# Relation-order positions of a four-layer graph network, computed in the second layer's stage

### What is the reference?

```python
edge_index = jnp.stack([src, dst])
h = relu(layernorm(x)); x = x + L0(h, W, a, base_w, spline_w, edge_index)   # attention, then a spline network
h = relu(layernorm(x)); x = x + L1(h, src, dst, W, b)                       # mean of neighbours
h = relu(layernorm(x)); x = x + L2(h, src, dst, edge_type_8, edge_weight, ...)  # two relational convolutions
h = relu(layernorm(x)); x = x + L3(h, edge_index, edge_type_4, ...)         # one attention for each of 4 relations

# L1
neigh = segment_sum(feature[src], dst); degs = segment_sum(1, dst)
out = relu(concatenate([feature, neigh / maximum(degs, 1)]) @ W + b)
# L3, for each relation r: softmax over the edges of type r into a node, weighted sum of (x @ W[r])[src]
```

### What does the change do?

`posA` and its tables are no longer made in `prepare`/`p0`. The bucket key is kept (`keyA`), and VectorE works in `dense_mean`: the count and the offsets before its first copy, the choice and half of the sum after it, the rest in the first three turns. TensorE does the two small products between its first and its second sum. The 0/1 array is fp16 there. `weights` of the mean stage lies in `m.rows`, and the loads of the next weights wait for the last table. The scatter's 17 rounds are dealt 0, 6, 5, 6 to the attention, mean, first and second relational stage.

```diff
-            project(m, nc, "p0", ..., then_vector=lambda v: positions(v, 1, 0), then_tensor=lambda pe: bucket_ends(pe, 1, 0))
+            project(m, nc, "p0", ...)
...
-            dense_attention(..., slab_in, lambda pool: scatter_a.run(pool, m.posA, m.rec_inA, 0, 5))
+            dense_attention(..., slab_in)
...
         dense_mean(m, nc, counts, relation_weights(0),
-                   lambda pool: scatter_a.run(pool, m.posA, m.rec_inA, 5, 11))
+                   lambda pool: scatter_a.run(pool, m.posA, m.rec_inA, 0, 6))
...
-                scatter_a.run(pool, m.posA, m.rec_inA, 11, 15)
+                scatter_a.run(pool, m.posA, m.rec_inA, 6, 11)
...
-                scatter_a.run(pool, m.posA, m.rec_inA, 15)
+                scatter_a.run(pool, m.posA, m.rec_inA, 11)
                 scatter_a.load(pool, m.ra)
```

In `dense_mean`:

```diff
-        weights = m.region[:, 0:2 * KC * D].rearrange("p (k d) -> p k d", d=D)
+        weights = m.rows[:, :, :]
@@ sync
+                sp.wait_ge(mapped, 1)
                 for dst, src in next_weights[:2]:
                     sp.dma_start(dst, src).then_inc(next_in, 16)
@@ gpsimd
+                pool.iota(iota_b ...); pool.iota(iota_c ...); pool.affine_select(out=tri ...)
+                pool.wait_ge(placed, 1)
                 beside(pool)
@@ tensor
                 sums(0)
+                pe.wait_ge(totals, 1)
+                pe.wait_ge(made, 3)
+                pe.matmul(m.ps[0:EP, 6, 0:NBA], tri[0:EP, 0:EP], row_tot[:, :], start=True, stop=True)
+                pe.matmul(m.ps[:, 7, 0:NBA], m.ones[0:EP, :], row_tot[:, :], start=True, stop=True).then_inc(ends_set, 1)
                 sums(1)
@@ vector
+                count_up()       # compare -> ind (fp16), scan -> cum, row_tot .then_inc(totals)
+                begin_at()       # waits ends_set; chunk starts, emptyA, cum += off
                 v.wait_ge(loaded, 32)
                 copy_hT(0)
+                choose()                 # cum *= ind
+                place(0, EC // 2)        # pos = sum over buckets, first half of the columns
                 for t in range(T):
                     if t + 1 < T:
                         copy_hT(t + 1)
...
+                    if t == 0:
+                        place(EC // 2, EC)
+                        hand_over()      # posA .then_inc(placed)
+                    elif t == 1:
+                        compare()        # [1, 208 x 40]
+                    elif t == 2:
+                        name_buckets()   # sum, accA, maxA, lastA, firstA .then_inc(mapped)
```

More of the change, by code:

```diff
@@ L199, in prepare @@
         counting = m.region[:, 2 * NBA * EC:2 * NBA * EC + NP]
-        posus = {0: m.posA, 2: m.posC}
+        posus = {2: m.posC}
         iota_b, iota_c = sb(P, [NBA]), sb(1, [NCA])
@@ L244, in positions @@
             link(v.tensor_copy(nchunk[:, 0:nb], nchunk_i[:, 0:nb]))
-            if o == 0:
-                link(v.tensor_scalar(m.emptyA[:, :], nchunk[:, 0:nb], 0.0, -MARK, ALU.is_equal, ALU.mult))
             link(v.tensor_tensor_scan(end_chunk[:, 0:nb], nchunk[:, 0:nb],
@@ L268, in positions @@
             link(v.tensor_scalar(cnt[:, 0:nch], cnt[:, 0:nch], float(nb - 1), None, ALU.min))
[L269 to L280, removed]
+            link(v.tensor_scalar(m.accC[:, :], cnt[:, 0:nch], float(AW), None, ALU.mult))
+            link(v.tensor_scalar(m.slotC[:, :], cnt[:, 0:nch], float(WINDOW), None, ALU.mult))
+            link(v.tensor_copy(m.place_chunk[:, :], tmp_i[:, 0, :]))
+            link(v.tensor_copy(m.place_lane[:, :], tmp_i[:, 1, :]))
         with nc.Block() as block:
@@ L341, in _ @@
                 link(v.tensor_scalar(tmp_i[:, 0, :], dst, 7, None, ALU.arith_shift_right))
-                link(v.scalar_tensor_tensor(out=key[:, 0, :], in0=tmp_i[:, 0, :], scalar=float(R4), in1=ty4,
+                link(v.scalar_tensor_tensor(out=m.keyA[:, :], in0=tmp_i[:, 0, :], scalar=float(R4), in1=ty4,
                                             op0=ALU.mult, op1=ALU.add))
@@ L353, in _ @@
                 positions(v, 0, 2)
-    return positions, bucket_ends
 def normalise_setup(m, v, ch, stats, mv, rstd, nbias, root_asked, root_done):
@@ L801, in _, with dense_attention @@
                     last.then_inc(closed, 1)
-def dense_attention(m, nc, st, counts, slabs, slab_in, beside):
+def dense_attention(m, nc, st, counts, slabs, slab_in):
     FIRST = 7
@@ L849, in _ @@
                     sp.wait_ge(stored[b], 16 * (T // 2))
-            @block.gpsimd
-            def _(pool):
-                beside(pool)
             @block.vector
@@ L977, in dense_mean @@
         bias = m.stage[:, 2, :]
-        weights = m.region[:, 0:2 * KC * D].rearrange("p (k d) -> p k d", d=D)
+        weights = m.rows[:, :, :]
+        iota_b, iota_c, tri = sb("iota_b", [P, NBA]), sb("iota_c", [1, NCA]), sb("tri", [P, P])
+        row_end, row_tot, off = sb("row_end", [EP, NBA]), sb("row_tot", [EP, NBA]), sb("off", [EP, NBA])
+        nchunk, nchunk_i, end_chunk = sb("nchunk", [P, NBA]), sb("nchunk_i", [P, NBA], I32), sb("end_chunk", [P, NBA])
+        cnt, pos, tmp_i = sb("cnt", [1, NCA]), sb("pos", [EP, EC]), sb("tmp_i", [EP, 2, EC], I32)
+        cum = m.region[0:EP, 0:NBA * EC]
+        ind = m.region[0:EP, NBA * EC:NBA * EC * 3 // 2].bitcast(F16)
+        mapw = m.region[0:1, 0:NCA * NBA].rearrange("p (c b) -> p c b", b=NBA)
+        cube = lambda a: a.rearrange("p (b c) -> p b c", b=NBA)
+        made, totals, ends_set, placed, mapped = (sem(n) for n in ("made", "totals", "ends_set", "placed", "mapped"))
         root_asked, root_done, norm_set, deg_set = (sem(n) for n in ("root_asked", "root_done", "norm_set", "deg_set"))
@@ L1000, in _ @@
             def _(pool):
+                pool.iota(iota_b[:, :], [[1, NBA]], base=0, channel_multiplier=0,
+                          allow_small_or_imprecise_dtypes=True).then_inc(made, 1)
+                pool.iota(iota_c[:, :], [[1, NCA]], base=0, channel_multiplier=0,
+                          allow_small_or_imprecise_dtypes=True).then_inc(made, 1)
+                pool.affine_select(out=tri[:, :], in_=m.ones[:, :], compare_op=ALU.is_gt, fill=0.0,
+                                   base=0, pattern=[[1, P]], channel_multiplier=-1).then_inc(made, 1)
+                pool.wait_ge(placed, 1)
                 beside(pool)
@@ L1062, in _, with count_up @@
                 v.tensor_copy(m.ix_src8[:, :], m.rc[:, :, A_SRC8])
+                link = ch.link
+                def count_up():
+                    v.wait_ge(made, 3)
+                    link(v.tensor_tensor(cube(ind), m.keyA[:, :].unsqueeze(1).broadcast_to([EP, NBA, EC]),
+                                         iota_b[0:EP, :].unsqueeze(2).broadcast_to([EP, NBA, EC]), op=ALU.is_equal))
+                    link(v.tensor_tensor_scan(cum, ind, m.zeros[0:EP, 0:1].broadcast_to([EP, NBA * EC]), 0.0, ALU.add, ALU.add))
+                    link(v.tensor_copy(row_end[:, :], cube(cum)[:, :, EC - 1]))
+                    link(v.tensor_copy(row_tot[:, 0:1], row_end[:, 0:1]))
+                    v.tensor_tensor(row_tot[:, 1:NBA], row_end[:, 1:NBA], row_end[:, 0:NBA - 1],
+                                    op=ALU.subtract).then_inc(totals, 1)
@@ new lines, in begin_at @@
+                def begin_at():
+                    v.wait_ge(ends_set, 1)
+                    link(v.tensor_scalar(nchunk[:, :], m.ps[:, 7, 0:NBA], 127.0, None, ALU.add))
+                    link(v.tensor_copy(nchunk_i[:, :], nchunk[:, :]))
+                    link(v.tensor_scalar(nchunk_i[:, :], nchunk_i[:, :], 7, None, ALU.arith_shift_right))
+                    link(v.tensor_copy(nchunk[:, :], nchunk_i[:, :]))
+                    link(v.tensor_scalar(m.emptyA[:, :], nchunk[:, :], 0.0, -MARK, ALU.is_equal, ALU.mult))
+                    link(v.tensor_tensor_scan(end_chunk[:, :], nchunk[:, :],
+                                              m.zeros[:, 0:1].broadcast_to([P, NBA]), 0.0, ALU.add, ALU.add))
+                    link(v.tensor_tensor(nchunk[:, :], end_chunk[:, :], nchunk[:, :], op=ALU.subtract))
+                    link(v.tensor_scalar(off[:, :], nchunk[0:EP, :], float(P), -1.0, ALU.mult, ALU.add))
+                    link(v.tensor_tensor(off[:, :], off[:, :], m.ps[0:EP, 6, 0:NBA], op=ALU.add))
+                    link(v.tensor_tensor(off[:, 1:NBA], off[:, 1:NBA], row_end[:, 0:NBA - 1], op=ALU.subtract))
+                    link(v.tensor_tensor(cube(cum), cube(cum), off[:, :].unsqueeze(2).broadcast_to([EP, NBA, EC]), op=ALU.add))
@@ new lines, in choose, with place, hand_over @@
+                def choose():
+                    link(v.tensor_tensor(cum, cum, ind, op=ALU.mult))
+                def place(first, last):
+                    link(v.tensor_reduce(pos[:, first:last], cube(cum)[:, :, first:last].rearrange("p b c -> p c b"), AX.X, ALU.add))
+                def hand_over():
+                    link(v.tensor_copy(tmp_i[:, 0, :], pos[:, :]))
```

(29 more changed lines are left out.)

### What does the profiler show before the change?

How to read it: one execution, slowest core, us unless ns; L and a number is a source line. 1 busy time by engine, 2 the same in 40 slices (tenths; PEclk the granted TensorE clock), 3 DMA queues, 4 the chain that set the end, 5 groups by cost and what they waited for, 6 DMA issues and landing times. The chain is left out here.

```text
span 2897.5 us, 32807 instructions
## 1 busy us (share of the span) xinstructions
PE 2284.2 (79%) x7191; PEld 1065.0 (37%) x7192; DVE 2128.9 (73%) x4420; ACT 1303.4 (45%) x3505; POOL 1310.2 (45%) x1262
## 2 busy tenths in 40 slices
PE   1257866598999899788798896899389974599988
PEld 1212344354444344333233342333233323344445
DVE  6899999844666511499567699555589987899976
ACT  0000000415888510244655443665166644588854
POOL 0000000714777672493677710777077740377710
PEclk9999599699999999999899998999699985699999
DMA  2000000403000140233878433877212213367720
GB/s 104 16 0 1 1 1 26 134 2 102 3 3 3 36 132 2 57 124 117 283 207 261 110 128 146 275 211 208 21 38 46 46 36 145 116 206 208 204 50 29
DMA packets 128565, 278.00 MB, mean 96 GB/s; under 512 B 33761, under 2 KB 36598, under 8 KB 128442
## 3 DMA queue, kind: packets, MB, share of 16 engines
q0 software_dynamic: 62480, 150.74, 19.9%
q1 hardware_dynamic: 65962, 125.83, 12.4%
HBM read 208.77 MB, written 67.34 MB: 95 GB/s over the span
## 5 line engine op out<-in xcount | busy, mean ns | idle before, releaser
L1450 POOL DMA_INDIRECT rows<-rel_table,ix_src x352 | 344.4, 978 | 287.6 <-POOLq L1877 178.1
L1517 PE MATMUL ps<-rows,stage 128*128 128x512 f32 x704 | 350.6, 620 | 91.1 <-DMA rows<-rel_table,ix_src 79.5
L1499 DVE TENSOR_TENSOR region<-region,ps 128x512 f32 x352 | 241.7, 687 | 136.4 <-PE ps L1517 107.5
L157 POOL DMA_INDIRECT recA<-rec_blk,pos_blk x170 | 300.2, 1766 | 72.8 <-issue 42.5
L1353 POOL DMA_INDIRECT rows<-xt_table,ib x208 | 200.5, 964 | 206.7 <-ACT ib L1321 142.2
L1977 PE MATMUL ps<-region,own 128*128 128x512 f32 x640 | 285.7, 606 | 0.0
L152 POOL COPY pos_blk<-posA 125x5 uint32 (+1 forms) x34 | 9.2, 272 | 592.4 <-POOLq L751 496.0
L1842 PE MATMUL ps<-region,rows 128*128 128x512 f32 x640 | 276.3, 592 | 0.0
L157 POOL DMA_INDIRECT recC<-rec_blk,pos_blk x170 | 227.2, 1337 | 72.4 <-issue 41.4
L1226 DVE TENSOR_REDUCE rows<-ps 128x8 f32<-128x1024 f32 x208 | 242.0, 1217 | 23.4 <-PE ps L1279 19.8
L1330 ACT ACTIVATE stage<-rows,region 128x64 f32<-128x64 f32 x832 | 220.3, 336 | 45.6 <-DMA rows<-xt_table,ib 34.3
(11 more groups left out here) (325 smaller groups left out, 4254.0 us busy)
## 6 DMA issues: line engine op xcount, KB each, us to landing
rel_table<-region SPq DMA_DIRECT2D x20, 1024.0 KB, 4.5
rel_table<-rows SPq DMA_DIRECT2D x20, 1024.0 KB, 4.2
xt_table<-stage SPq DMA_DIRECT2D x40, 256.0 KB, 2.0
region<-xt_table SPq DMA_DIRECT2D x10, 1024.0 KB, 13.7
region<-in_w SPq DMA_DIRECT2D x9, 1024.0 KB, 22.7
region<-in_spline_wT SPq DMA_DIRECT2D x8, 1024.0 KB, 5.3
region<-in_basis SPq DMA_DIRECT2D x8, 1024.0 KB, 15.7
count_table<-region SPq DMA_DIRECT2D x10, 640.0 KB, 3.3
```

What stands on the lines that cost most here:

```text
L157: pool.indirect_dma_start(out=self.table, out_offset=bass.IndirectOffsetOnAxis(ap=m.pos_blk[:, u, j:j + 1], axis=0), in_=m.rec_blk[:, u, j ...
L1450: pool.indirect_dma_start(out=m.rows[:, c % G, :], out_offset=None, in_=table, in_offset=bass.IndirectOffsetOnAxis(ap=index[:, c:c + 1], a ...
L1499: v.tensor_tensor(acc, acc, m.ps[:, 2 * s, :], op=ALU.add).then_inc(added, 1)
L1517: pe.matmul(m.ps[:, 2 * s, :], onehot[:, c % HOT, :], m.rows[:, g, :], start=True, stop=True).then_inc(summed, 1)
```

### What were the times without the change?

| what | value |
|---|---|
| median of three runs | 2899.83 us (2897.82 to 2902.0) |
| the profiled execution's own time; its span | 2899.43 us; 2897.5 us |
| busy: TensorE, VectorE, ScalarE, GpSimd | 79%, 73%, 45%, 45% |
| first projection's last copy on VectorE starts | 87.88 us |
| end of attention's scatter; GpSimd's next work | 590.6 us; 681.15 us |
| mean stage: GpSimd starts, its last scatter starts | 1008.29 us, 1109.20 us |
| mean stage: VectorE idle in each turn; its last work starts | 13.78 us; 1188.56 us |
| first relational stage: GpSimd starts; idle at its end | 1190.27 us; 51.17 us |
| second relational stage: GpSimd starts, load of `ra` issued | 1627.38 us, 1682.92 us |
| GpSimd's next work after it | 1810.46 us |
| start of one block of five to that of the next, VectorE quiet | 1628.67 to 1637.14 us |
| load of `ra`, 832 KB, issue to landing | 4.8 us |
| large steps of `posA`: compare, scan, add, multiply, sum | 7.23, 14.32, 7.24, 7.24, 12.71 us |
| the chunk table: compare, sum | 8.81, 8.81 us |

### Faster or slower?

The edit saved 1.4% of the run time.

The changed kernel takes 2860.77 us, median of four runs (2855.62 to 2863.42), against 2899.28 us (2897.82 to 2902.0), also of four, before: a ratio of 0.9864 with a 95% interval of 0.9846 to 0.9882, that is 38.5 us less. The prediction was 2871 us, in a range of 2857 to 2885.

A forecast was written before the change was run, and what follows sets the result against it. The prediction took the kernel as a row of stages, each closed when its last engine is done. It summed 2899.8 - 72 + 12 + 1 + 30 = 2872 us and predicted 2871 us, range 2857 to 2885.

The forecast's parts named there:

- gain of 72 us: End of first projection: without the positions VectorE works out alone, the stage ends about 88 to 90 us; about 72 us gained.
- the mean stage 12 us longer: Mean stage: after its first sum TensorE waits for the per-bucket totals and goes on near 1039.5, about 12 us later.
- all later work hidden: Mean stage: the rest (7.2, 7.2, 12.7, 8.8, 8.8 us) fits the 13.8 us VectorE waited every turn, costing nothing more.
- the longer scatter 30 us: Second relational stage: twelve blocks for four, three remaining after the mixing (25 us), then landing and load (8 us); about 30 us later.
- The 24.4 us: Scatter beside VectorE's mixing: a block of five took (1315.97 - 1218.48) / 4 = 24.4 us, against 8.4 quiet.
- 0 to 3 us more: First relational stage: ten scatter blocks for eight, going into 51 us of idle GpSimd; 0 to 3 us.

### Why was the prediction right, and which term was mis-sized?

**The main cause.** The kernel is 38.5 us faster (2860.8 against 2899.3) because VectorE no longer works alone for 74.2 us at the end of the first projection. There the positions in relation order ran from 87.95 to 161.7 us while the other engines had nothing to do but two small products on TensorE, and the sort started at 162.24 us; after the change it starts at 88.02. With the positions put back there and the scatter left as the change deals it, the kernel took 2945.2 us, 84 more than the changed kernel and 47 more than before. In the profiled executions, which lie 91.9 us apart, 57.5 us had come together before the first relational stage; 32.5 more came in the two relational stages (202.3 and 227.7 us against 194.4 and 203.1), whose instructions are the same. The prediction's gain of 72 us was the right step and nearly the right size. (Its terms add up to 2870.8 us, not to the 2872 that it gives as their sum.)

**The work's new place.** The prediction had the mean stage 12 us longer, because TensorE has to wait for the counts before its second sum, and all later work hidden in VectorE's idle time of each turn. It got 13.1 us longer. TensorE waited 10.68 us for the counts, and the sum after it took 11.76 us, at a mean granted clock of 0.75 (1.2 and 2.4 GHz are the two levels), where the next one took 8.75. The clock was no term of the prediction, and it costs some 2 us of the 13.1, since before the change too this sum took longer, 9.5 us (1028.84 to 1038.38). With the two small products put behind the second sum the stage came down by 10.0 us, to 3.1 more than before the change. The later parts did cost nothing: GpSimd's last scatter call of that stage ended at 1111 us, 12 us before VectorE was done.

**An unpriced gain.** The prediction took nothing for the attention stage, which loses its scatter. It took 176.9 us instead of 181.5, and about 177 in three other kernels without that scatter, so taking the scatter out is what gave some 4.5 us. Two parts of it show in the trace: TensorE's clock in the last slice of the stage, 1.00 instead of 0.96, and a step of building diagonals on VectorE beside the scatter (2.05 instead of 2.56 us for ten). The rest was not followed.

**The mis-sized term: the scatter in the second relational stage.** GpSimd issues the scatter there in blocks of five calls beside VectorE's mixing, ten runs of 24 steps, one run to a tile. The prediction gave the longer scatter 30 us, from blocks that take 20 to 24 us beside the mixing and three that remain when it ends. The stage got 20.0 us longer (203.1 against 183.1): 18.7 of them lie between the end of the mixing and the next gather (24.1 us against 5.4), where three calls of one block, a whole block and the load stand alone. With four of its six rounds left out the stage was back at 183.1: that the scatter ends this stage is shown.

But a block has no price of its own. After each gap in VectorE's mixing one to four scatter calls go through in 1.2 to 1.7 us, although the next run has begun, and the call behind them is held until about 1.06 us after the end of a run, when a gap (0.04 to 0.19 us in this stage) or the end of the mixing has come. How many calls a gap serves depends on how the blocks fall against the runs. In the changed kernel it is mostly a whole block to each run of 16.1 us, and ten are out when the call that is held over the last two runs starts. With the positions back in the first projection it is 26.3 us a block and seven are out, so that the same twelve blocks cost 44.6 us instead of 20.0. The two stages are the same instruction by instruction; the first run of the mixing ended 34.2 us after the stage's start in one and 33.6 in the other. The 24.4 us that the prediction took from the trace of the kernel before was the mean of four blocks of 29.5, 19.8, 20.0 and 28.9 us, not a rate. That the changed kernel came out 10 us below the forecast is for the most part luck: its blocks fell well, and nothing in the prediction had said that they would.

That the gaps decide was shown by two kernels. With VectorE waiting for its own last step before each eight steps, no call was held, a block took 10.8 us, the stage 186.2 us and the kernel 2841.1 us, 20 less than the changed one. With such a wait before the last tile alone, the call held for 24.9 us over the two last runs became one of 12.3, though that kernel's blocks came every 26.2 us and it took 2881.9 us.

The Trainium skill, SBUF — State Buffer, section "Who interferes with whom", says that VectorE and GpSimd share one pair of ports as an exclusive lock, that an instruction of VectorE with two inputs in SBUF takes its read side, and that the one that comes second blocks for the whole instruction. A copy on GpSimd that started 0.07 us after VectorE's comparison of 8.80 us took 8.81 us, which agrees. Beside the mixing, whose steps follow each other every 0.67 us (15.99 / 24), the same copy took 0.74 us instead of 0.21, about one step, which agrees too: a read of GpSimd comes between two steps although no gap parts them. So such a lock, held for one instruction, does not explain the scatter calls that were held for 7 to 28 us, over 10 to some 40 steps. They were let go 1.06 us after VectorE came to a stop, and so was a call that fell beside the comparison in the kernel with the two small products moved (8.42 us, until 1.07 us after the comparison's end). What holds them, and why one to four calls pass first, no run here shows.

**The first relational stage.** Predicted 0 to 3 us more, it was 0.9 us less (194.4 against 195.3) in the changed kernel. This is less sure a step than it looks: with the same five rounds it took 198 to 203 us in three other kernels whose instructions in this stage were the same, and with two blocks more, meant for the 35 us in which GpSimd stood idle at its end, 218.5 us, one call held for 24.8 us over the two last runs.

**What stays open.** From the first gather after the second relational stage to the end the profiled execution is 2.7 us longer than before (1089.8 us against 1087.0), with nothing changed there. And the changed kernel with the small products behind the second sum took 2879.6 us although its mean stage was 10 us shorter; 20 us of loss show in its relational stages, while its profiled execution, at 2862.4 us, was 15 to 20 us shorter than its others, whose blocks were not seen.

### What carries over to other kernels?

Look first for the engine that works alone at a stage's end: moving that work into another stage's idle time paid 74 us here and cost 13. Before filling idle time on GpSimd with indirect DMAs, look at what VectorE does there: beside long unbroken chains of two-input steps only a few calls pass before one waits for a gap, their cost is set by where they fall and not by a rate, and calls that are left at the end stand alone: here 20 us, on top of the 13. A wait of VectorE on its own last step before each eight steps cost 0.25 us in 16 and let all of them through.

### What did the runs show of the hardware that was not expected?

- In the two relational stages scatter calls of 1.2 us were held for 7.0 to 28.2 us, always until 1.0 to 1.1 us after a run of VectorE's mixing had ended, and never when the runs had gaps every eight steps (5.4 us): then none of the 110 calls took over 2.35 us.
- Between two held calls one to four others went through in 1.2 to 1.7 us while VectorE's run went on, and so did GpSimd's copy of 125x40 values, in 0.74 us instead of 0.21. A chain of VectorE without a gap does not shut GpSimd out as such.
- In the kernels without an added wait the mixing of the last two tiles had no gap between them, and every hold of over 12.3 us lay there.
- Writing and reading a 0/1 array as fp16 instead of fp32 changed neither the comparison that writes it (7.23 us) nor the scan over it (14.32 us).
- After 10.7 us without a product a sum of 20 products took 11.76 us at a mean granted clock of 0.75, the next one 8.75 at 1.00.
- The second relational stage took 203.1 or 227.7 us with the same instructions in it; the first run of the mixing ended 34.2 us after the stage's start in one and 33.6 us in the other.
